# A gated cross-attention block on eight cores: the out-projection and the values product in whole fp32, GpSimd emptied, new orders on TensorE, ScalarE and VectorE

## The chip, the cores and the metric

One Trainium2 chip, eight cores, each running the same program on its own batch element, with no exchange between them. The time is the device time of the slowest core in microseconds, the median of several runs.

## What is computed

```python
x = x + tanh(g_xattn[0]) * xattn(layernorm(x), ctx, ctx, mask, wq, wk, wv, wo)
x = x + tanh(g_ffn[0]) * ffn(layernorm(x), W_gate, W_up, W_down)
# xattn: 32 query heads, 8 key/value heads, head size 128, 128 rows, width 512
q, k = rope(query @ wq), rope(key @ wk);  v = value @ wv
w = softmax(where(mask, q k^T / sqrt(128), -1e9));  out = (w v) @ wo
# ffn: width 1376
h = silu(x W_gate^T) * (x W_up^T);  y = h W_down^T
```

All of it is float32. Per core: x and ctx are 128 x 512, `wq` and `wo` 8 MB each, `wk` and `wv` 2 MB each, the three feed-forward weights 2.8 MB each; some 28 MB of weights pass through each core once.

## The kernel before

**Units.** The weights are cut into units of 128 x 2048 numbers (1 MB). `("kv", p)` is the key and value weights of two heads; `("q", g)` the query weights of head group g (4 query heads that share one key/value head); `("o", g)` the rows of the out-projection for the same group; `("gu", n)` gate and up columns of the feed-forward; `("down", n)` its second product, half a unit. Each is a chain of four chunks k (two for down), a chunk being a 128 x 128 stationary by a 128 x 512 moving operand. The list `units` fixes the order in which SyncE loads them into a ring of `RAW` buffers `raw`. The first six are loaded in quarters ("banks", 256 KB, a semaphore each), the rest in one piece. A load waits until the unit `RAW` places ahead of it has been read to its end.

**Split products.** A whole fp32 product is one matmul of fp32 operands. Most products are split instead: an operand is written as a high part (type fp32r, a copy by ScalarE, `high`, L614) and a low part (the difference, `low`, L841 on VectorE and L1096 on GpSimd), and `product` issues three fp32r matmuls, high by high, low by high, high by low (L351 to L353). `LOW_BY` says who makes the low part of each quarter of a unit. Units in `WHOLE` (the first three: kv 0, q 0, q 1) skip this and go as whole products from `raw` (L409). The values (`take_v`, `split_v`), the transposed probabilities (`take_probs`, `split_probs`) and the attention outputs (`take_outputs`, `split_outputs`) are split as well.

**The chain of one head group g.** Project q g (TensorE); multiply by cosine and sine (`turn_pairs`, VectorE, three instructions, L905 to L907); add the two (`rotate`, GpSimd, L1109); four transposes (`turn_rope`, L434); copy to `q_t` (`take_rope`, L677). Then `scores` (L443), always into the one bank `ps_s`, which waits for the exponentials of g-1; `row_max` on VectorE (mask bound L922, then reduce L925); `exponentials` (ScalarE, four of 128 x 128, L686); `invert_sums`; `normalise` (GpSimd, L1115); four transposes (`turn_probs`, L450); copy and split; `weigh_values` into the one bank `ps_o`, which waits until the outputs of g-1 have been copied; `take_outputs`; `project_out`, accumulated in `ps_acc`.

After group 7's `project_out` comes the second layer norm (`ln_moments`, `centre_rows`, `turn_rows`, `take_rows`), with `keep_clock` matmuls on zeros to bridge it, then the feed-forward: `silu_gate`, `gate_hidden`, `turn_hidden`, `take_hidden`, `split_hidden`, `down`, and `add_ffn` writes the result.

**What sets the order.** Nothing is scheduled by a tool: each engine runs the calls written out by hand for it at the end of its block, strictly in that order. An instruction that waits holds up all that stands behind it on its engine.

Of the kernel before, what the change touches and what calls it, by code (L numbers as in the profile page):

```python
# [9 lines left out]
P = 128  # L10
# [12 lines left out]
RAW = 6  # L23
BY_BANK = 6
UNSPLIT = 3
SPLIT = 5
AHEAD = 3
BEHIND = 3
QUERIES = 4
FW = BANK // 2  # L30
# [5 lines left out]
def gated_cross_attention_block(  # L36
# [65 lines left out]
    WHOLE = units[0:UNSPLIT]  # L102
# [8 lines left out]
    LOW_BY = {"kv": "vvvg", "q": "vgvg", "o": "vgvg", "gu": "vgvg", "down": "vg"}  # L111

    def lows_of(unit, by):

        return [(unit, a, b) for (a, b), e in zip(cut(unit, LOW), LOW_BY[unit[0]]) if e in by]

    split_order = units[len(WHOLE):]
# [19 lines left out]
    with ExitStack() as ctx:  # L137
# [15 lines left out]
        v_hi = sb("v_hi", [P, G, P], F32R)  # L153
        v_lo = sb("v_lo", [P, G, P], F32R)
        pt_hi = sb("pt_hi", [P, 2, HPG * P], F32R)
        pt_lo = sb("pt_lo", [P, 2, HPG * P], F32R)
        ot_hi = sb("ot_hi", [P, 2, HPG * P], F32R)
        ot_lo = sb("ot_lo", [P, 2, HPG * P], F32R)
        hid_hi, hid_lo = pt_hi[:, :, 0:FW], pt_lo[:, :, 0:FW]
# [9 lines left out]
        rope_c = sb("rope_c", [P, 2, HPG, P])  # L169
        rope_s = sb("rope_s", [P, 2, HPG, P])  # L170
# [4 lines left out]
        silu, hid = (t[:, :, 0:2, :].rearrange("p n h r -> p n (h r)") for t in (rope_c, rope_s))  # L175
# [105 lines left out]
        def turn_read(turn):  # L281

            kind, n = turn
            if kind == "x":
                return xn_lo_ok, n + 1
            if kind == "p":
                return pt_lo_ok, n + 1
            if kind == "h":
                return hid_lo_ok, n + 1
            return rope_t_ok, rope_no[turn] + 1  # L290
# [57 lines left out]
        def _(pe):  # L348
# [27 lines left out]
            def project(unit, some=range(KC)):  # L376
# [3 lines left out]
                if 0 in some:  # L380
                    if n >= 2:
# [6 lines left out]
                        if before[0] == "kv":  # L388
                            pe.wait_ge(v_lo_ok, before[1] + 1)
# [63 lines left out]
            def weigh_values(g):  # L453
                pe.wait_ge(pt_lo_ok, g + 1)
                pe.wait_ge(v_lo_ok, g // 2 + 1)
                if g >= 1:
                    pe.wait_ge(ot_lo_ok, g)
                product(ps_o[:, :], (v_hi[:, g, :], v_lo[:, g, :]), (pt_hi[:, g % 2, :], pt_lo[:, g % 2, :]),
                        True, True).then_inc(o_done, 1)

            def project_out(g, some=range(HPG)):
                pe.wait_ge(ot_lo_ok, g + 1)
# [3 lines left out]
                for h in some:  # L466
                    weights_ready(("o", g), h * BANK, (h + 1) * BANK)
                    c = slice(h * P, (h + 1) * P)
# [29 lines left out]
            project(("kv", 0), (0, 1))  # L498
            turn_rows(0)
            project(("kv", 0), (2, 3))  # L500
            project(("q", 0))
            project(("q", 1), (0, 1))
            turn_rope(("kv", 0))
            project(("q", 1), (2, 3))
            turn_rope(("q", 0))
            project(("q", 2), (0, 1))

            scores(0)
            project(("q", 2), (2, 3))
            turn_rope(("q", 1))  # L510
            project(("q", 3))
            project(("kv", 1), (0,))
            turn_rope(("q", 2))
            project(("kv", 1), (1,))
            turn_probs(0)
            project(("kv", 1), (2, 3))

            scores(1)
            turn_rope(("q", 3))
            weigh_values(0)  # L520
            project(("q", 4))
            turn_rope(("kv", 1))
            project(("q", 5))
            project(("kv", 2), (0,))

            scores(2)
            turn_probs(1)
            turn_rope(("q", 4))
            project(("kv", 2), (1, 2, 3))
            turn_rope(("q", 5))  # L530
            project(("q", 6), (0, 1))

            scores(3)
            project(("q", 6), (2, 3))
            project_out(0, (0, 1))
            turn_rope(("kv", 2))
            weigh_values(1)
            project_out(0, (2, 3))
            project(("q", 7), (0,))
            turn_probs(2)  # L540

            scores(4)
            project(("q", 7), (1, 2, 3))
            project(("kv", 3), (0, 1, 2))
            turn_rope(("q", 6))
            project(("kv", 3), (3,))

            scores(5)
            turn_probs(3)
            weigh_values(2)  # L550
            turn_rope(("q", 7))
            project_out(1, (0,))
            turn_rope(("kv", 3))
            project_out(1, (1, 2, 3))
            turn_probs(4)

            scores(6)
            weigh_values(3)
            turn_probs(5)
            project_out(2)  # L560
            weigh_values(4)

            scores(7)
            project_out(3, (0, 1, 2))
            turn_probs(6)
# [678 lines left out]
```

## Time and profile before

| | us |
|---|---|
| median of 3 runs (144.28 to 145.0) | 144.42 |
| profiled execution: span from first to last instruction, slowest core (core 2) | 142.2 |
| span of the eight cores | 136.8 to 142.2 |
| TensorE, VectorE, GpSimd, ScalarE busy | 120.3, 114.6, 100.4, 87.6 |

The profiled execution has no separate total: its span of 142.2 lies 2.2 below the median of the timed runs, which also hold the start and the end of the program. Engines count as busy while an instruction runs, and for VectorE and GpSimd also while it is held up by something inside, so a long instruction need not be a working one. Matmuls are pipelined: a matmul's duration overlaps the next, and what one costs is the distance from its start to the next start. A 128 x 512 whole fp32 matmul leaves two records.

### The profile page before, as it was taken

The page shows a single profiled execution, that of the slowest core. Times are in us where ns is not written, and L with a number is a line of the kernel's source. Part 1 is how long each engine was busy: PE and PEld are TensorE (multiplying, and loading weights), DVE is VectorE, ACT ScalarE, POOL GpSimd, SP SyncE. Part 2 cuts the span into 40 slices and gives each one's busy share as a digit, 9 for nine tenths or more (in the row PEclk, how much of TensorE's full clock was granted, in tenths as well). Part 3 has the DMA queues.
Part 4 walks back from the last instruction along what each step waited for, and adds up shares of the span by engine and source line. Part 5 has one row for each costly group of instructions (what it writes and reads, how often), then busy time and mean ns, then how long its engine had stood idle before and what let it go on. Part 6 is the DMA issues. An engine that isn't in the chain of part 4 may idle for free.

```text
span 142.2 us, 2414 instructions; the slowest of 8 cores (136.8 to 142.2 us)
## 1 busy us (share of the span) xinstructions
PE 120.3 (85%) x544; PEld 87.3 (61%) x544; DVE 114.6 (81%) x165; ACT 87.6 (62%) x179; POOL 100.4 (71%) x74
## 2 busy tenths in 40 slices
PE   5359896599999996999779889999976997899790
PEld 5224342476576674868548678878765775687570
DVE  0021280799999999999999999999999899999942
ACT  4001141969488974979349879999770776867310
POOL 0000203659999999989949999869993999999500
PEclk9999999779999999999999999999999999999999
DMA  1999999999999996799294077684566625550002
GB/s 16 76 379 220 314 243 265 374 329 335 323 318 327 327 355 189 274 290 300 32 383 177 9 265 233 228 288 172 172 270 189 256 81 171 170 191 2 0 0 74
DMA packets 8477, 30.63 MB, mean 215 GB/s; under 512 B 1072, under 2 KB 1968, under 8 KB 6032
## 3 DMA queue, kind: packets, MB, share of 16 engines
q1 hardware_dynamic: 8464, 30.48, 66.4%
q8 instruction: 5, 0.08, 0.2%
q14 instruction: 8, 0.07, 0.1%
HBM read 30.21 MB, written 0.26 MB: 214 GB/s over the span
## 4 chain that ended last, share of the span: by engine, by line
PE 26%; DVE 24%; issue 13%; SPq 13%; DMA 7%; ACT 7%; POOL 6%; DVEq 1%; ACTq 0%; POOLq 0%
DVE w_lo L841 14%; SPq L321 10%; PE bank L351 8%; DMA raw<-in_w_kv 7%; PE bank L353 7%; PE bank L352 7%; ACT w_hi L614 4%; POOL w_lo L1096 2%; DVE rope_c L905 2%; POOL prob L1115 2%; ACT prob L686 2%; DVE bank L922 2%; POOL rotated L1109 1%; DVE rope_s L906 1%; DVE rope_s L907 1%
## 5 line engine op out<-in xcount | busy, mean ns | idle before, releaser
L1096 POOL TENSOR_TENSOR w_lo<-raw,w_hi 128x512 fp32r<-128x512 f32 (+1 forms) x47 | 73.0, 1577 | 3.2 <-ACT w_hi L614 3.2
L841 DVE TENSOR_TENSOR w_lo<-raw,w_hi 128x512 fp32r<-128x512 f32 (+1 forms) x54 | 69.2, 1303 | 4.6 <-ACT w_hi L614 4.5
L614 ACT ACTIVATE w_hi<-raw 128x1024 fp32r<-128x1024 f32 (+3 forms) x57 | 52.4, 958 | 7.4 <-DMA raw<-in_w_q 6.5
L1109 POOL TENSOR_TENSOR rotated<-rope_c,rope_s 128x512 f32<-128x512 f32 (+1 forms) x12 | 15.6, 1296 | 14.4 <-DVE rope_s L907 12.5
L351 PE MATMUL bank<-w_hi,xn_hi 128*128 128x512 f32 (+1 forms) x48 | 20.0, 417 | 4.9 <-DVE w_lo L841 3.2
L353 PE MATMUL bank<-w_hi,xn_lo 128*128 128x512 f32 (+1 forms) x48 | 18.7, 389 | 0.0
L352 PE MATMUL bank<-w_lo,xn_hi 128*128 128x512 f32 (+1 forms) x48 | 18.5, 386 | 0.0
L686 ACT ACTIVATE prob<-bank,nmax 128x128 f32<-128x128 f32 x32 | 11.3, 367 | 7.2 <-DVE nmax L925 7.1
L351 PEld LDWEIGHTS bank<-w_hi,xn_hi 128*128 128x128 f32 x48 | 9.1, 190 | 9.4 <-issue 8.3
L351 PE MATMUL bank<-w_hi,ot_hi 128*128 128x512 f32 x32 | 13.3, 416 | 1.4 <-DVE ot_lo L841 0.8
L1115 POOL TENSOR_TENSOR prob<-prob,rinv 128x512 f32<-128x512 f32 x8 | 11.4, 1429 | 2.6 <-DVE rinv L931 2.6
L353 PE MATMUL bank<-w_hi,ot_lo 128*128 128x512 f32 x32 | 12.6, 392 | 0.0
L352 PE MATMUL bank<-w_lo,ot_hi 128*128 128x512 f32 x32 | 12.5, 391 | 0.0
L353 PEld LDWEIGHTS bank<-w_hi,xn_lo 128*128 128x128 f32 x48 | 9.2, 191 | 1.9
L443 PEld LDWEIGHTS bank<-k_t,q_t 128*128 128x128 f32 x64 | 9.0, 207 | 2.0 <-issue 1.5
L443 PE MATMUL bank<-k_t,q_t 128*128 128x128 f32 x64 | 9.2, 290 | 1.0 <-ACT prob L686 1.0
L352 PEld LDWEIGHTS bank<-w_lo,xn_hi 128*128 128x128 f32 x48 | 9.2, 192 | 1.1
L905 DVE TENSOR_TENSOR rope_c<-bank,tables 128x512 f32<-128x512 f32 (+1 forms) x12 | 7.1, 592 | 3.4 <-PE bank L409 3.4
L1101 POOL TENSOR_TENSOR rstd<-vareps,minus_half 128x1 f32<-128x1 f32 x2 | 1.1, 548 | 12.0 <-DVE vareps L883 12.0
L409 PE MATMUL bank<-raw,c_raw 128*128 128x512 f32 x8 | 5.7, 850 | 3.8 <-DMA c_raw<-in_ctx_t 3.8
L351 PEld LDWEIGHTS bank<-w_hi,ot_hi 128*128 128x128 f32 x32 | 6.0, 188 | 4.4 <-issue 3.5
L841 DVE TENSOR_TENSOR pt_lo<-bank,pt_hi 128x512 fp32r<-128x512 f32 (+2 forms) x14 | 7.8, 558 | 1.1 <-ACT pt_hi L718 0.8
(76 smaller groups left out, 194.1 us busy)
## 6 DMA issues: line engine op xcount, KB each, us to landing
raw<-in_w_o SPq DMA_DIRECT2D x8, 1024.0 KB, 6.1
raw<-in_w_gu SPq DMA_DIRECT2D x5, 1024.0 KB, 5.0
raw<-in_w_q SPq DMA_DIRECT2D x16, 256.0 KB, 10.5
raw<-in_w_q SPq DMA_DIRECT2D x4, 1024.0 KB, 15.0
raw<-in_w_down SPq DMA_DIRECT2D x5, 512.0 KB, 4.5
raw<-in_w_kv SPq DMA_DIRECT2D x8, 256.0 KB, 9.0
raw<-in_w_kv SPq DMA_DIRECT2D x2, 1024.0 KB, 14.5
raw<-in_w_gu_last SPq DMA_DIRECT2D x1, 384.0 KB, 3.4
```

The costliest lines, as they stand in the source:

```text
L321: sp.dma_start(raw[:, n, c], source[unit[0]][unit[1]][:, c]).then_inc(first_in[n][i], 16)
L351: pe.matmul(out_ps, lh, rh, start=first, stop=False)
L352: pe.matmul(out_ps, lh, rl, start=False, stop=False)
L353: return pe.matmul(out_ps, ll, rh, start=False, stop=last)
L443: mm = pe.matmul(ps_s[:, h * P:(h + 1) * P], q_t[:, g % QUERIES, h, :], k_t[:, g, :], start=True, stop=True)
L614: act.activation(piece_of(piece, "hi"), piece_of(piece, "raw"), ACT.Copy).then_inc(w_hi_ok, 1)
L686: e = act.activation(prob[:, g % 2, h, :], ps_s[:, h * P:(h + 1) * P], ACT.Exp, bias=nmax[:, g % 2, h:h + 1], scale=-1.0, accum_out=rsum[: ...
L841: return dve.tensor_tensor(out_lo, whole, f32(hi), ALU.subtract)
L905: dve.tensor_tensor(rope_c[:, n % 2, 0:h, :], ps, over_heads(cos, h), ALU.mult)
L1096: pool.tensor_tensor(piece_of(piece, "lo"), piece_of(piece, "raw"), f32(piece_of(piece, "hi")), ALU.subtract).then_inc(w_lo_pool_ok, 1)
L1109: pool.tensor_tensor(rotated[:, n % 2, 0:h, :], rope_c[:, n % 2, 0:h, :], rope_s[:, n % 2, 0:h, :], ALU.add).then_inc(rotated_ok, 1)
L1115: pool.tensor_tensor(p4, p4, rinv[:, g % 2, :].unsqueeze(2).broadcast_to([P, HPG, S]), ALU.mult).then_inc(prob_ok, 1)
```

## The change

- `NATIVE`: besides kv 0, q 0 and q 1, all eight o units are whole: four fp32 matmuls per unit straight from `raw`, no high or low part, and the outputs are copied once to `ot_whole`.
- Probabilities and values are kept whole: `weigh_values` is one fp32 matmul; `split_probs`, `split_v` and `split_outputs` are no longer called.
- GpSimd makes no low part. VectorE makes all of them, up to 1024 columns in one instruction. `rotate` goes to VectorE, `normalise` to ScalarE as four copies of 128 x 128 with a scale. GpSimd keeps two one-column instructions.
- `turn_pairs` is one instruction that writes both products; `row_max` is cut into `bound_rows` and `row_max`.
- `RAW` 6 to 8, `SPLIT` 5 to 4 (the ring of high and low parts), `AHEAD` 3 to 2: the units' order is now kv0 q0 q1 q2 kv1 q3 q4 kv2 q5 o0 q6 kv3 o1 q7 o2 to o7, while the hand-written loads of the first six are still issued as q 2, q 3, kv 1.
- New orders on TensorE, ScalarE and VectorE.

```diff
-RAW = 6
+RAW = 8
-UNSPLIT = 3
-SPLIT = 5
-AHEAD = 3
+SPLIT = 4
+AHEAD = 2
+NATIVE = [("kv", 0), ("q", 0), ("q", 1), ("o", 0), ("o", 1), ("o", 2), ("o", 3), ("o", 4), ("o", 5), ("o", 6), ("o", 7)]
...
-    LOW_BY = {"kv": "vvvg", "q": "vgvg", "o": "vgvg", "gu": "vgvg", "down": "vg"}
+    WIDE = {"v": 1, "V": 2, "g": 1, "G": 2}
+    LOW_BY = {(kind, n): by for kind, row in {
+        "kv": ("", "VV", "VV", "VV"),
+        "q": ("", "", "VV", "VV", "VV", "VV", "VV", "VV"),
...
             def weigh_values(g):
-                pe.wait_ge(pt_lo_ok, g + 1)
-                pe.wait_ge(v_lo_ok, g // 2 + 1)
+                pe.wait_ge(probs_t_ok, g + 1)
+                pe.wait_ge(values_ok, g // 2 + 1)
                 if g >= 1:
-                    pe.wait_ge(ot_lo_ok, g)
-                product(ps_o[:, :], (v_hi[:, g, :], v_lo[:, g, :]), (pt_hi[:, g % 2, :], pt_lo[:, g % 2, :]),
-                        True, True).then_inc(o_done, 1)
+                    pe.wait_ge(*outputs_read(g - 1))
+                pe.matmul(ps_o[:, :], values[:, g, :], probs_t[:, g % 2, :], start=True, stop=True).then_inc(o_done, 1)
...
+                    if g in WHOLE_OUT:
+                        b = slice(h * BANK, (h + 1) * BANK)
+                        pe.wait_ge(*arrived((("o", g), b.start, b.stop)))
+                        mm = pe.matmul(ps_acc[:, :], ot_whole[:, g % 2, c], raw[:, unit_no[("o", g)] % RAW, b],
+                                       start=False, stop=g == G - 1 and h == HPG - 1)
+                        continue
...
+            def normalise(g):
+                act.wait_ge(rinv_ok, g + 1)
+                for h in range(HPG):
+                    p = act.activation(prob[:, g % 2, h, :], prob[:, g % 2, h, :], ACT.Copy, scale=rinv[:, g % 2, h:h + 1])
+                p.then_inc(prob_ok, 1)
...
-                dve.tensor_tensor(rope_c[:, n % 2, 0:h, :], ps, over_heads(cos, h), ALU.mult)
-                dve.tensor_tensor(rope_s[:, n % 2, 0:h, 0:half], ps[:, :, half:P], over_heads(sin[:, 0:half], h), ALU.mult)
-                dve.tensor_tensor(rope_s[:, n % 2, 0:h, half:P], ps[:, :, 0:half], over_heads(sin[:, half:P], h),
-                                  ALU.mult).then_inc(rope_ok, 1)
+                dve.tensor_tensor(roped[:, n % 2, :, 0:h, :], heads(ps).unsqueeze(1).broadcast_to([P, 2, h, P]),
+                                  tables[:, :, :].unsqueeze(2).broadcast_to([P, 2, h, P]), ALU.mult).then_inc(rope_ok, 1)
...
+            def rotate(unit):
+                n, h = rope_no[unit], rope_heads(unit)
+                dve.wait_ge(rope_ok, n + 1)
...
+                dve.tensor_tensor(rotated[:, n % 2, 0:h, :].rearrange("p h (a r) -> p h a r", a=2), by_cos,
+                                  by_sin[:, :, ::-1, :], ALU.add).then_inc(rotated_ok, 1)
```

ScalarE, from the high parts of q 2's second half (`first_in3`) to the exponentials of group 0. `first_in4_1` is the load of the second quarter of unit 4 or 5: before, unit 4 is q 3 and unit 5 kv 1; in the change unit 4 is kv 1 and unit 5 q 3. Before:

```order
L614 ACTIVATE w_hi<-raw 128x512 [waits first_in4_0]
L632 ACTIVATE bound<-bound 128x128 [waits bound_cmp]
L614 ACTIVATE w_hi<-raw 128x512 [waits first_in4_1]
L614 ACTIVATE w_hi<-raw 128x512 [waits first_in4_2]
L614 ACTIVATE w_hi<-raw 128x512 [waits first_in4_3]
L614 ACTIVATE w_hi<-raw 128x512 [waits first_in5_0]
L686 ACTIVATE prob,rsum<-bank5,nmax 128x128 [waits s_max_ok]
```

and in the change:

```order
L648 ACTIVATE w_hi<-raw 128x512 [waits first_in4_0]
L666 ACTIVATE bound<-bound 128x128 [waits bound_cmp]
L648 ACTIVATE w_hi<-raw 128x512 [waits first_in4_1]
L648 ACTIVATE w_hi<-raw 128x512 [waits first_in4_2]
L710 ACTIVATE q_t<-bank2 128x512 [waits rope_turned]
L648 ACTIVATE w_hi<-raw 128x512 [waits first_in4_3]
L648 ACTIVATE w_hi<-raw 128x512 [waits first_in5_0]
L719 ACTIVATE prob,rsum<-bank5,nmax 128x128 [waits s_max_ok]
```

The exponentials of group 0 now stand behind all four quarters of kv 1, where they stood behind its first quarter alone.

VectorE, from the first mask bound (group 0) to the next. `w_lo` are low parts, `roped` or `rope_c` and `rope_s` the rotation's products. Before:

```order
L922 TENSOR_TENSOR bank5<-bank5,bound 128x512 [waits s_done,bound_ok]
L925 TENSOR_REDUCE nmax<-bank5 128x4 [waits s_bound_ok]
L841 TENSOR_TENSOR w_lo<-raw,w_hi 128x512 [waits w_hi_ok]
L905 TENSOR_TENSOR rope_c<-bank1,tables 128x512 [waits unit_done,rotated_ok]
L906 TENSOR_TENSOR rope_s<-bank1,tables 128x4x64
...
L931 RECIPROCAL rinv<-rsum 128x4 [waits exp_ok]
L841 TENSOR_TENSOR w_lo<-raw,w_hi 128x512 [waits w_hi_ok] x2
```

and in the change:

```order
L953 TENSOR_TENSOR bank5<-bank5,bound 128x512 [waits s_done,bound_ok]
L873 TENSOR_TENSOR w_lo<-raw,w_hi 128x1024 [waits w_hi_ok]
L959 TENSOR_REDUCE nmax<-bank5 128x4 [waits s_bound_ok]
L873 TENSOR_TENSOR w_lo<-raw,w_hi 128x1024 [waits w_hi_ok] x2
L965 RECIPROCAL rinv<-rsum 128x4 [waits exp_ok]
L935 TENSOR_TENSOR roped<-bank1,tables 128x1024 [waits unit_done,rotated_ok]
L953 TENSOR_TENSOR bank5<-bank5,bound 128x512 [waits s_done]
L945 TENSOR_TENSOR rotated<-roped 128x512 [waits rope_ok,rope_turned]
```

A low part now stands between the bound and the row maximum, low parts are twice as wide, and the rotation's sum is there too.

TensorE in the change, from the scores of group 7 to the second layer norm; `L487` is a whole out-projection chunk, `L475` a values product, `L467` four transposes of probabilities. Before, each of these chunks and values products was three rows, L351, L352 and L353.

```order
L460 MATMUL bank5<-k_t,q_t 128x128 x4
L475 MATMUL bank6<-probs_t,values 128x512
L487 MATMUL bank7<-raw,ot_whole 128x512 x5
L475 MATMUL bank6<-probs_t,values 128x512
L467 MATMUL bank4<-idn,prob 128x128 x4
L487 MATMUL bank7<-raw,ot_whole 128x512 x4
L475 MATMUL bank6<-probs_t,values 128x512
L487 MATMUL bank7<-raw,ot_whole 128x512 x10
L374 MATMUL bank5<-silence 128x128 x7
```

Nineteen of the 32 out-projection chunks and three of the eight values products stand behind the last scores.

## Rows read from the trace of the kernel before

**Rows 1.** The page: busy us, share of the span, instructions.

```profile
PE 120.3 (85%) x544; PEld 87.3 (61%) x544; DVE 114.6 (81%) x165; ACT 87.6 (62%) x179; POOL 100.4 (71%) x74
```

**Rows 2.** VectorE's timeline on core 3: start, us, what; second bound, `add_ffn`.

```profile
38.04 0.69 DVE L922 TENSOR_TENSOR bank<-bank,bound 128x512 f32<-128x512 f32 x1
...
133.66 0.88 DVE L872 SCALAR_TENSOR_TENSOR x_out<-bank,gate_tanh,c_raw 128x256 f32<-128x256 f32 x2 [1.45 <-PE bank L353]
```

**Rows 3.** Groups by line and form: count, busy us, mean ns, idle before.

```profile
L1096 POOL TENSOR_TENSOR w_lo<-raw,w_hi 128x512 fp32r<-128x512 f32 x46 | 71.9, 1586 | 3.2 <-ACT w_hi L614 3.2
L841 DVE TENSOR_TENSOR w_lo<-raw,w_hi 128x512 fp32r<-128x512 f32 x53 | 68.5, 1315 | 4.6 <-ACT w_hi L614 4.5
L632 ACT ACTIVATE bound<-bound 128x128 f32<-128x128 f32 x1 | 0.3, 309 | 0.8 <-DVE bound L867 0.8
```

**Rows 4.** VectorE in order of time: start, us, what.

```profile
39.94 0.68 DVE L841 TENSOR_TENSOR w_lo<-raw,w_hi 128x512 fp32r<-128x512 f32 x1
40.54 0.68 DVE L841 TENSOR_TENSOR pt_lo<-bank,pt_hi 128x512 fp32r<-128x512 f32 x1
...
43.48 0.69 DVE L922 TENSOR_TENSOR bank<-bank,bound 128x512 f32<-128x512 f32 x1
...
103.75 4.55 DVE L841 TENSOR_TENSOR w_lo<-raw,w_hi 128x512 fp32r<-128x512 f32 x3
108.22 0.69 DVE L877 BATCH_NORM_STATS2 stats<-bank 128x6 f32<-128x512 f32 x1
...
139.05 0.88 DVE L872 SCALAR_TENSOR_TENSOR x_out<-bank,gate_tanh,c_raw 128x256 f32<-128x256 f32 x2 [1.45 <-PE bank L353]
```

**Rows 5.** TensorE in order of time, for the distance between starts.

```profile
16.69 0.59 PE L409 MATMUL bank<-raw,x_out 128*128 128x512 f32 x1
...
20.12 0.59 PE L409 MATMUL bank<-raw,x_out 128*128 128x512 f32 x1
...
65.99 1.06 PE L443 MATMUL bank<-k_t,q_t 128*128 128x128 f32 x8
66.81 0.48 PE L351 MATMUL bank<-w_hi,xn_hi 128*128 128x512 f32 x1
...
76.78 0.60 PE L434 MATMUL bank<-idn,rotated 128*128 128x128 f32 x4
77.14 0.48 PE L351 MATMUL bank<-w_hi,ot_hi 128*128 128x512 f32 x1
...
93.42 0.40 PE L351 MATMUL bank<-w_hi,ot_hi 128*128 128x512 f32 x1
...
94.11 0.40 PE L351 MATMUL bank<-w_hi,ot_hi 128*128 128x512 f32 x1
```

**Rows 6.** ScalarE in order of time.

```profile
31.67 0.63 ACT L614 ACTIVATE w_hi<-raw 128x512 fp32r<-128x512 f32 x1 [0.77 <-DMA raw<-in_w_kv]
32.29 0.37 ACT L686 ACTIVATE prob<-bank,nmax 128x128 f32<-128x128 f32 x1
...
33.79 1.68 ACT L614 ACTIVATE w_hi<-raw 128x512 fp32r<-128x512 f32 x3
...
37.37 1.06 ACT L614 ACTIVATE w_hi<-raw 128x1024 fp32r<-128x1024 f32 x1 [1.42 <-DMA raw<-in_w_q]
...
92.21 1.28 ACT L637 ACT_TABLE_LOAD   x1
```

**Rows 7.** Windows: us, busy of each engine, granted clock, DMA share, GB/s.

```profile
24.00:26.00 2.00, 0.04 (x1) 0.07 (x1) 0.69 (x1) 1.52 (x4) 0.12 (x1) 1.00 1.02 370
27.00:30.00 3.00, 2.69 (x10) 2.43 (x10) 3.00 (x5) 2.15 (x6) 1.69 (x2) 0.50 1.01 349
...
84.30:101.50 17.20, 17.20 (x85) 13.94 (x83) 16.01 (x23) 15.54 (x34) 15.43 (x12) 1.00 0.68 244
```

**Rows 8.** TensorE around the second layer norm: zeros, then gu 0.

```profile
106.90 1.72 PE L357 MATMUL bank<-silence 128*128 128x128 f32 x14
...
111.17 0.47 PE L351 MATMUL bank<-w_hi,xn_hi 128*128 128x512 f32 x1
```

More of the change, by code:

```diff
@@ L101, in gated_cross_attention_block @@
     BANKED = units[0:BY_BANK]
-    WHOLE = units[0:UNSPLIT]
+    WHOLE = [unit for unit in units if unit in NATIVE]
+    WHOLE_OUT = [g for g in range(G) if ("o", g) in WHOLE]
+    SPLIT_OUT = [g for g in range(G) if ("o", g) not in WHOLE]
     def cut(unit, step):
@@ L554, in _ @@
[L554 to L561, printed above, removed]
+            weigh_values(0)
+            project(("q", 3), (0, 1, 2))
+            turn_rope(("kv", 1))
+            project(("q", 3), (3,))
+            turn_probs(1)
+            project(("q", 4), (0,))
+            scores(2)
+            weigh_values(1)
+            project(("q", 4), (1, 2))
+            turn_rope(("q", 3))
@@ new lines, in _ @@
+            project(("q", 4), (3,))
+            project(("kv", 2), (0, 1))
+            scores(3)
+            project(("kv", 2), (2, 3))
+            turn_probs(2)
+            project(("q", 5), (0,))
+            turn_rope(("q", 4))
+            project(("q", 5), (1,))
+            weigh_values(2)
+            project(("q", 5), (2,))
+            turn_rope(("kv", 2))
+            project(("q", 5), (3,))
+            turn_probs(3)
+            scores(4)
+            project_out(0, (0, 1, 2))
@@ new lines, in _ @@
+            turn_rope(("q", 5))
+            project_out(0, (3,))
+            project(("q", 6), (0, 1, 2))
+            weigh_values(3)
+            scores(5)
+            turn_probs(4)
+            project(("q", 6), (3,))
+            project(("kv", 3))
+            turn_rope(("q", 6))
+            project_out(1, (0,))
+            turn_probs(5)
+            turn_rope(("kv", 3))
+            project_out(1, (1, 2))
+            scores(6)
+            project_out(1, (3,))
+            project(("q", 7), (0, 1))
@@ L741, in _ @@
+            take_outputs(0)
+            take_rope(("q", 2))
+            normalise(1)
+            take_v(1)
+            take_rope(("kv", 1))
             high(("q", 4), (1,))
[L742 removed]
+            take_probs(1)
+            high(("kv", 2))
+            take_outputs(1)
             high(("q", 5), (0,))
+            exponentials(2)
             take_rope(("q", 3))
[L745 removed]
             high(("q", 5), (1,))
[L748 to L749 removed]
@@ L783, in _ @@
-            take_probs(4)
-            high(("o", 3), (1,))
-            take_outputs(3)
-            take_probs(5)
-            exponentials(6)
-            take_v(3)
-            high(("o", 4))
+            take_rope(("kv", 2))
+            high(("kv", 3), (0,))
+            take_probs(3)
+            high(("kv", 3), (1,))
+            high(("q", 7))
+            exponentials(4)
+            take_outputs(2)
+            take_rope(("q", 5))
+            normalise(4)
+            take_probs(4)
@@ L791, in _ @@
+            exponentials(5)
+            normalise(5)
+            take_rope(("q", 6))
+            take_v(3)
+            take_probs(5)
+            take_rope(("kv", 3))
+            take_outputs(3)
+            exponentials(6)
+            normalise(6)
+            take_probs(6)
+            high(("gu", 0), (0,))
+            take_rope(("q", 7))
+            high(("gu", 0), (1,))
             take_outputs(4)
-            high(("o", 5), (0,))
+            high(("gu", 1))
             exponentials(7)
@@ L1051, in _ @@
-            low(("gu", 0))
+            low(("gu", 2))
+            low(("down", 0))
             ln_moments(1, ps_acc[:, :])
```

447 lines of the change are left out of this document (161 added, 286 removed), and 8 rows, old and new, of the table turns.

## The prediction

> **What bounds the kernel now.** I read the page's busy times first [rows 1]: TensorE is busy 120.3 of 142.2 us and VectorE 114.6, so shares alone name no bound. Then the groups by form [rows 3]: VectorE makes 53 low parts of 128 x 512 at a mean of 1.315 us, GpSimd 46 at 1.586. Then VectorE's timeline [rows 4]. The low part at 39.94 has a successor at 40.54, so it cost 0.60; the three at 103.75 took 4.55. The first ran while GpSimd was between two jobs, the three beside GpSimd's own low parts: two engines reading from SBUF stand in each other's way, and more than half of VectorE's 68.5 us in that group is that. Last, the cores. On core 2 the second mask bound starts at 43.48 and `add_ffn` at 139.05 [rows 4]; on core 3, whose weights came earlier, 38.04 and 133.66 [rows 2]. Both stretches last 95.6 us. So from there to the end no core waits for memory: VectorE's line of jobs sets the pace, and the cores differ only in when their first weights land.
>
> **TensorE's prices.** Starts, not durations, count [rows 5]. Three fp32r matmuls take 93.42 to 94.11, 0.69, so a split chunk costs 0.69. A whole fp32 matmul leaves two records; eight records go from 16.69 to 20.12, 0.429 each, so a whole chunk costs 0.86. Four scores cost 0.82, four transposes 0.36. The change turns 32 chunks of `project_out` and 8 values products from split to whole: 40 x 0.17 = 6.8 us more on TensorE. The page "FP8 and Floating Point Precision" of the Trainium skill (TensorE Precision Notes) has true fp32 as four passes through the array; four passes at the 0.23 that one fp32r matmul takes here would be 0.92 a chunk, and the end of attention would come 2.3 us later than in my sum. The row of whole products decides: 0.86.
>
> **VectorE's load.** Gone: 16 low parts of o units, the splits of probabilities, outputs and values (20 instructions of some 0.6 or less), and GpSimd's interference. Added: all other low parts, as 1024-column instructions, and twelve sums of the rotation. One of 1024 costs at most twice 0.60 and, with one start-up saved, I take 1.15; the units from q 2 to down 0 hold 25 of them, 29 us. Rotation products and sums 17.5, bounds and maxima 10, sums' inverses 1: under 60 us between the first bound and the layer norm, where before the 65 us from the second bound to the statistics [rows 4] were full. So VectorE ceases to be the bound, and ScalarE (loses 16 high parts of o units, 15 us; gains 32 copies in `normalise`, 7 to 10 us) does not become it by load. TensorE does.
>
> **Start, up to the second scores.** Loads and their order are unchanged up to q 4. On core 2 the first quarter of kv 1 lands at 31.62 and q 4 at 37.32 (each ended a ScalarE wait [rows 6]); seven quarters in 5.7 us put the last quarter of kv 1 at 34.06. ScalarE's order, before, put the exponentials of group 0 behind the first quarter; now they stand behind the fourth and one quarter of q 3. High parts follow each other at 0.53 (three in 1.68 [rows 6]), the four exponentials take 1.35 (from 32.29 to the high part at 33.79, less the gap). So: 34.1, + 0.53 twice and the copy of q 1 ahead of them, exponentials 35.5 to 36.85. The scores of group 1 need them, since there is one bank: 36.95. TensorE has done q 2 and one chunk of kv 1 by 35.0 and waits 1.9.
>
> **From 36.95 to the end of `project_out` 7.** TensorE has 31 split chunks (21.2 us), 40 whole (34.3), seven scores (5.7), fourteen sets of four transposes (5.0), three of two (0.5): 66.7. Between 84.30 and 101.50 it was busy all 17.2 us [rows 7] with 22 products, one scores, two sets of transposes, 16.7 by the same prices in 13 pieces: 0.04 a switch. Some 62 pieces make 2.8. I then followed the new orders on the three engines, instruction by instruction, with these prices. TensorE finds its operand late for 2.4 us in all: 0.3 at the transposes of probabilities 0 (four copies of `normalise`, bounded above by 0.31 each, the only 128 x 128 scaled copy [rows 3]; I take 0.22 for all but the last, since copies overlap their ends by 0.1), 0.35 at kv 2's first chunk, 0.9 at values product 6, the rest in pieces under 0.15. The 0.9 is ScalarE's: exponentials 7 end at 92.4, the table load (1.28 [rows 6]) comes before the outputs of group 5, which product 6 waits for. End: 36.95 + 66.7 + 2.8 + 2.4 = 108.9. Before, the last chunk ended when the zeros began, 106.9 [rows 8]. **Attention ends 2.0 later.**
>
> **Layer norm.** Before, the statistics started at 108.22, 1.3 after the last chunk, because VectorE was busy with the three low parts that began at 103.75 [rows 4]. Now VectorE has nothing left there, so they start 0.35 after it (estimated: the 0.17 by which a matmul's duration outlasts the distance to the next start [rows 5], and as much for the signal): **0.97 saved.** `take_x_mid` moves ahead of the last `take_rows`, 0.5 us that the first two chunks of gu 0 cover. If that cover is gone, 0.3.
>
> **Feed-forward.** gu 0 started at 111.17 [rows 8], `add_ffn` at 139.05 [rows 4]: 27.9. TensorE's own list is 31 split chunks of full width 21.2, gu 5 1.4, transposes 1.1, 24 switches 1.1, 0.35 to `add_ffn`: 25.2. Low parts for gu 0 to gu 2 and down 0 are ready beforehand, the rest are 11 us of VectorE in 25, alone on the port. **2.7 saved.** The buffers are free in time: gu 3's load starts when o 4 is finished, some 15 us before gu 3 is needed.
>
> **Sum.** 2.0 - 0.97 - 2.7 = -1.67 against a span of 142.2; the 2.2 between span and median stays: 144.42 - 1.67 = **142.8**. GpSimd's leaving is worth much on VectorE and little in time, because TensorE takes the bound over at once with 6.8 us more to do.
>
> **Rivals.**
> *TensorE never late.* My 1.9 and 2.4 of waits are made of several small estimates. If kv 1 lands sooner on the slowest core, or ScalarE is quicker, up to 2.4 goes: 140.4 to 141.8. For it: ScalarE idles before the change and loses load. 0.22.
> *The clock.* TensorE did nothing between 24 and 26 and its granted clock fell to 0.50, 1.2 GHz, for 27 to 30 [rows 7]. In the change it stands still more between 24 and 37: for q 2's low part, for the rotation of q 1, for kv 1, for exponentials 0. If the low level is granted at 36.95 for a stretch of that length, scores 1 and two chunks of kv 1 cost twice, 2.2 more, less 0.4 that the wait for probabilities 0 swallows. 144.6: no change. That TensorE's clock halves when idle is also what "TensorE: Matmul & The Clock Gate" of the Trainium skill says (The HAM clock gate); so far the trace agrees. 0.14.
> *ScalarE's line, the slower side.* `normalise` now stands in ScalarE's strict order between high parts of 0.95 each, and each group passes ScalarE three times (exponentials, scaling, copy). Where TensorE gets to the transposes or the values product before that, it waits. It decides once `normalise` takes over about 1.4 us (0.35 a copy), or one more high part is ahead: 0.5 to 0.7 in six of eight groups, 3.3 us: 146.0, slower. For it: at the probabilities of groups 1 and 7 I find no slack. Against: 0.9 of it at group 5, more at 3 and 6. 0.17.
> *Four equal passes* (the page's rule above, as a mechanism of this kernel): forty whole chunks at four times 0.23; attention ends 2.3 later, 145.1. The eight records at 0.429 speak against. 0.05.
> *The change does not do what it says:* VectorE stays slow without GpSimd, since its 1.3 has another cause (ScalarE's or the loads' traffic). Then VectorE is the bound: 60 us grow by some 25, 160 and more. The 0.60 at 39.94, with ScalarE and the loads running, speaks against. 0.02.
>
> **How the numbers follow.** My case has 0.40, and its own range is 142.0 to 143.6. This measurement can tell 0.5%, 0.7 us, from no change. Faster by more: 0.39 of my case and 0.22 of TensorE never late: 0.61. Within: the clock's 0.14, 0.01 of mine, some of the four passes and of ScalarE's line at half its price, 0.04: 0.19. Slower: 0.20. The range takes in 140.4 and 146.0 and leaves out the 0.02, the worse half of ScalarE's line and an early end of the first rival.
>
> **What would show it.** Right: TensorE busy without gaps over 1 us from 40 to the layer norm; whole chunks at 0.86; VectorE's busy time near 85, with low parts of 1024 at 1.2; GpSimd at nothing; scores 1 near 37; statistics within 0.5 of the last chunk; 25 us from gu 0 to `add_ffn`. Wrong: scores 1 before 36 or after 38; a clock of 0.50 after 37; transposes of probabilities waiting for `normalise` in most groups; waits for weights after 40.

## The result and the profile after

The change takes 147.44 us (median of four runs, 146.74 to 148.43), the kernel before in the same session 144.58: a ratio of 1.0178, 95% interval 1.0142 to 1.0214. It is 2.9 us slower, where 142.8 was forecast. The medians here are of all runs, while the ratios leave out the runs in which the cores of one die were granted a lower clock and took longer. The profiled execution has a span of 145.2 on core 2.

The page of the change, to be held against [rows 1]:

```profile
PE 126.3 (87%) x504; PEld 82.4 (57%) x504; DVE 81.7 (56%) x115; ACT 81.6 (56%) x195; POOL 1.4 (1%) x7
```

VectorE lost 33 us of work and TensorE gained 6.0. The groups by form on core 2, to be held against [rows 3], show the new low parts, the whole chunks (two records each) and the four scalings:

```profile
L873 DVE TENSOR_TENSOR w_lo<-raw,w_hi 128x1024 fp32r<-128x1024 f32 x33 | 39.6, 1219 | 11.5 <-ACT w_hi L648 11.2
L487 PE MATMUL bank<-raw,ot_whole 128*128 128x512 f32 x64 | 29.3, 592 | 0.0
L726 ACT ACTIVATE prob<-prob,rinv 128x128 f32<-128x128 f32 x32 | 10.3, 409 | 1.5 <-DVE rinv L965 1.5
```

**The start.** ScalarE and VectorE on core 2 around the mask bound:

```profile
32.69 0.63 ACT L648 ACTIVATE w_hi<-raw 128x512 fp32r<-128x512 f32 x1 [4.90 <-DMA raw<-in_w_kv]
33.23 0.29 ACT L666 ACTIVATE bound<-bound 128x128 f32<-128x128 f32 x1
33.79 1.39 ACT L648 ACTIVATE w_hi<-raw 128x512 fp32r<-128x512 f32 x2 [0.27 <-DMA raw<-in_w_kv]
...
36.61 0.36 ACT L719 ACTIVATE prob<-bank,nmax 128x128 f32<-128x128 f32 x1
...
37.98 1.68 ACT L648 ACTIVATE w_hi<-raw 128x512 fp32r<-128x512 f32 x3
```

```profile
33.62 0.70 DVE L953 TENSOR_TENSOR bank<-bank,bound 128x512 f32<-128x512 f32 x1 [4.33 <-ACT bound L666]
34.23 1.21 DVE L873 TENSOR_TENSOR w_lo<-raw,w_hi 128x1024 fp32r<-128x1024 f32 x1
35.37 0.68 DVE L959 TENSOR_REDUCE nmax<-bank 128x4 f32<-128x512 f32 x1
```

TensorE on the same core, up to the second scores:

```profile
35.59 0.77 PE L368 MATMUL bank<-w_hi,xn_hi 128*128 128x512 f32 x1 [4.35 <-DVE w_lo L873]
36.15 0.63 PE L369 MATMUL bank<-w_lo,xn_hi 128*128 128x512 f32 x1
...
39.14 0.63 PE L370 MATMUL bank<-w_hi,c_lo 128*128 128x512 f32 x1
39.57 1.59 PE L460 MATMUL bank<-k_t,q_t 128*128 128x128 f32 x8
...
49.64 1.05 PE L460 MATMUL bank<-k_t,q_t 128*128 128x128 f32 x8
```

Read as one chain: ScalarE waits 4.90 for kv 1's first quarter; the mask bound, which needs nothing of it, stands behind it; VectorE waits 4.33 for that bound and only then makes the low part of q 2's second half; TensorE waits 4.35 for that. Then nine fp32r matmuls take from 35.59 to 39.57, 0.43 apart (the first 0.56), where 0.23 is the distance at the full clock [rows 5]. The windows tell the granted clock, the third number from the end of each row (columns as in [rows 7]):

```profile
30.00:34.00 4.00, 1.25 (x7) 0.81 (x5) 0.38 (x1) 1.03 (x3) 0.00 (x0) 0.93 1.01 349
34.00:40.00 6.00, 4.41 (x12) 3.61 (x13) 5.63 (x7) 5.87 (x18) 0.00 (x0) 0.50 1.00 326
40.00:42.00 2.00, 2.00 (x12) 1.82 (x12) 0.73 (x2) 0.82 (x3) 0.00 (x0) 0.83 0.99 332
```

TensorE was busy 1.25 of the 4 us before its clock fell to 0.50, 1.2 GHz. "TensorE: Matmul & The Clock Gate" of the Trainium skill (The HAM clock gate) has the clock halve for an idle TensorE; the trace agrees.

In the kernel before, scores 1 stood behind seven more chunks (q 3 and three of kv 1) and two more sets of transposes, and came at 40.82 (this view is cut off at 41, so it holds only two of the eight records):

```profile
40.82 0.38 PE L443 MATMUL bank<-k_t,q_t 128*128 128x128 f32 x2
```

By the prediction's prices that is 7 x 0.69 + 2 x 0.36 = 5.5 us less ahead of scores 1, and it came 1.25 earlier. The largest part of the rest is the wait of 4.35 above; the nine matmuls at the low clock took 1.9 longer than at 0.23, and against both stand the waits that the kernel before had in this stretch.

**Group 7 and the end.** The table load ahead of the outputs of group 5, the values product that waits for them, and TensorE and VectorE up to the last sum, to be held against [rows 4, 6, 8]:

```profile
96.45 1.28 ACT L671 ACT_TABLE_LOAD   x1
...
97.86 0.58 ACT L741 ACTIVATE ot_whole<-bank 128x512 f32<-128x512 f32 x1
...
98.58 1.10 PE L475 MATMUL bank<-probs_t,values 128*128 128x512 f32 x2 [1.45 <-ACT ot_whole L741]
```

```profile
104.50 8.75 PE L487 MATMUL bank<-raw,ot_whole 128*128 128x512 f32 x20
113.09 1.72 PE L374 MATMUL bank<-silence 128*128 128x128 f32 x14
...
116.60 0.47 PE L368 MATMUL bank<-w_hi,xn_hi 128*128 128x512 f32 x1
```

```profile
113.36 0.70 DVE L909 BATCH_NORM_STATS2 stats<-bank 128x6 f32<-128x512 f32 x1 [9.11 <-PE bank L487]
...
142.13 0.88 DVE L904 SCALAR_TENSOR_TENSOR x_out<-bank,gate_tanh,c_raw 128x256 f32<-128x256 f32 x2 [1.55 <-PE bank L370]
```

VectorE had been idle 9.11 us when the statistics began: the bound has gone to TensorE, as forecast. On core 2, before and after:

| stretch | before | after | difference |
|---|---|---|---|
| start to scores 1 | 40.82 | 39.57 | -1.25 |
| scores 1 to statistics | 67.40 | 73.79 | +6.39 |
| statistics to `add_ffn` | 30.83 | 28.77 | -2.06 |
| sum | 139.05 | 142.13 | +3.08 |

In the middle stretch TensorE had 5.5 of moved work and 6.8 of whole products more to do, and took 6.4 longer: by these prices VectorE's relief is worth some 6 us there. It does not pay for 6.8 unless the work moved behind scores 1 also lets scores 1 come early, and that is what the start withheld.

### The profile page after: what moved, and what is told of

Read it like the earlier page. It is cut to its first block, busy times and chain, and to the rows that moved or that the text cites. A ratio compares the mean times of both kernels' runs of the same rounds, so it can differ in the third digit from the quotient of the medians.

```text
span 145.2 us, 2098 instructions; the slowest of 8 cores (138.2 to 145.2 us)
## 1 busy us (share of the span) xinstructions
PE 126.3 (87%) x504; PEld 82.4 (57%) x504; DVE 81.7 (56%) x115; ACT 81.6 (56%) x195; POOL 1.4 (1%) x7
## 4 chain that ended last, share of the span: by engine, by line
PE 61%; SPq 11%; DMA 10%; ACT 7%; issue 6%; DVE 2%; DVEq 1%; ACTq 0%
PE bank L487 15%; PE bank L368 11%; PE bank L370 10%; PE bank L369 10%; DMA raw<-in_w_kv 10%; SPq L338 8%; PE bank L460 4%; PE bank L475 4%; PE bank L467 3%; ACT w_hi L648 2%; PE bank L451 2%; ACT prob L719 2%; PE bank L500 1%; PE bank L374 1%; ACT ot_whole L741 1%
## 5 line engine op out<-in xcount | busy, mean ns | idle before, releaser
L873 DVE TENSOR_TENSOR w_lo<-raw,w_hi 128x1024 fp32r<-128x1024 f32 (+3 forms) x36 | 41.3, 1167 | 11.7 <-ACT w_hi L648 11.4
L648 ACT ACTIVATE w_hi<-raw 128x1024 fp32r<-128x1024 f32 (+3 forms) x41 | 36.5, 924 | 10.7 <-DMA raw<-in_w_q 5.2
L487 PE MATMUL bank<-raw,ot_whole 128*128 128x512 f32 x64 | 29.3, 592 | 0.0
L487 PEld LDWEIGHTS bank<-raw,ot_whole 128*128 128x128 f32 x64 | 11.5, 190 | 11.1 <-issue 11.0
L935 DVE TENSOR_TENSOR roped<-bank,tables 128x1024 f32<-128x1024 f32 (+1 forms) x12 | 12.5, 1043 | 8.3 <-PE bank L426 6.3
L953 DVE TENSOR_TENSOR bank<-bank,bound 128x512 f32<-128x512 f32 x8 | 5.6, 695 | 10.1 <-PE bank L460 5.8
L726 ACT ACTIVATE prob<-prob,rinv 128x128 f32<-128x128 f32 x32 | 10.3, 409 | 1.5 <-DVE rinv L965 1.5
L475 PE MATMUL bank<-probs_t,values 128*128 128x512 f32 x16 | 8.4, 605 | 1.4 <-ACT ot_whole L741 1.4
L426 PE MATMUL bank<-raw,x_out 128*128 128x512 f32 x16 | 7.9, 606 | 0.9 <-DMA raw<-in_w_q 0.8
L945 DVE TENSOR_TENSOR rotated<-roped 128x512 f32<-128x512 f32 (+1 forms) x12 | 7.2, 598 | 0.7 <-DVE roped L935 0.5
```

The lines of the kernel that those rows point to most:

```text
L426: mm = pe.matmul(to, (c_raw if kind == "kv" else xn)[:, k, :], raw[:, m % RAW, c], start=k == 0, stop=k == KC - 1)
L475: pe.matmul(ps_o[:, :], values[:, g, :], probs_t[:, g % 2, :], start=True, stop=True).then_inc(o_done, 1)
L487: mm = pe.matmul(ps_acc[:, :], ot_whole[:, g % 2, c], raw[:, unit_no[("o", g)] % RAW, b], start=False, stop=g == G - 1 and h == HPG - 1)
L648: act.activation(piece_of(piece, "hi"), piece_of(piece, "raw"), ACT.Copy).then_inc(w_hi_ok, 1)
L873: return dve.tensor_tensor(out_lo, whole, f32(hi), ALU.subtract)
L935: dve.tensor_tensor(roped[:, n % 2, :, 0:h, :], heads(ps).unsqueeze(1).broadcast_to([P, 2, h, P]), tables[:, :, :].unsqueeze(2).broadcast_ ...
```

## Experiments

Below, "scores 1" is the time at which TensorE starts the scores of group 1. From there to the statistics the change takes 73.2 to 74.3 us on every core, whether its scores 1 comes at 32.2 or at 39.6: that stretch is TensorE's. Ratios are to the kernel before, run in the same session (144.4 to 144.7).

| run | us | ratio, 95% interval |
|---|---|---|
| mask bound first | 148.56 | 1.0228, 1.0164 to 1.0292 |
| kv 1 loaded before q 3 | 144.37 | 0.9968, 0.9940 to 0.9995 |
| both | 144.01 | 0.9932, 0.9892 to 0.9971 |
| clock held | 146.86 | 1.0134, 1.0047 to 1.0221 |
| mask bound first, clock held | 148.44 | 1.0271, 1.0219 to 1.0323 |
| table load later | 145.54 | 1.0084, 1.0043 to 1.0125 |
| o 4 to o 7 in parts | 146.61 | 1.0091, 1.0051 to 1.0132 |
| four edits together | 141.57 | 0.9756, 0.9710 to 0.9801 |
| and exponentials 0 earlier | 140.87 | 0.9700, 0.9651 to 0.9748 |
| the same, all o whole | 141.25 | 0.9764, 0.9732 to 0.9795 |
| o 2 to o 7 in parts | 153.83 | 1.0604, 1.0561 to 1.0648 |
| the same, other order | 144.76 | 1.0015, 0.9985 to 1.0044 |

**1. The mask bound ahead of kv 1's first quarter.**

```diff
             high(("q", 2), (2, 3))
+            bound_scores()
             high(("kv", 1), (0,))
-            bound_scores()
```

> The changed kernel with ScalarE's preparation of the mask bound moved ahead of the high part of kv 1's first quarter; nothing else. Theory A (the mask bound stood behind kv 1's load, VectorE's bound of group 0 and the low part of q 2's second half stood behind the mask bound, TensorE behind that): the first bound starts near 30 instead of 33.6, q 2's second half near 31 instead of 35.6, the second scores near 38.0 instead of 39.6, since exponentials 0 are now what they wait for; 1.5 to 2.2 us faster than the change, 145.3 to 145.9. Rival B (kv 1's late landing alone is the bound, the mask's place is not): under 0.5, the second scores stay within 0.5 of 39.6. Rival C (TensorE's low clock is the cost): under 1.

TensorE on core 3 (the kv 1 quarter landed at 31.95), and its windows:

```profile
38.28 2.04 PE L460 MATMUL bank<-k_t,q_t 128*128 128x128 f32 x8 [1.29 <-ACT prob L719]
...
50.41 0.83 PE L460 MATMUL bank<-k_t,q_t 128*128 128x128 f32 x6
```

```profile
34.00:38.00 4.00, 0.94 (x3) 0.48 (x3) 2.45 (x2) 3.99 (x13) 0.00 (x0) 0.89 0.98 329
38.00:42.00 4.00, 3.72 (x13) 3.36 (x14) 2.96 (x5) 2.85 (x9) 0.00 (x0) 0.50 1.00 322
```

The chain is cut: scores 1 waits for the exponentials and no longer for the low part. But TensorE now does its work earlier and stands idle just ahead of scores 1, the low level comes behind it, and scores 1 to scores 2 take 12.1 us instead of 10.1. The four cores that get their weights late start scores 1 at 37.4 to 39.4, those of the change at 38.5 to 39.6. The time did not improve (the two intervals overlap), and the 145.3 to 145.9 expected did not come.

**2. The loads in the order of the work, alone and with the first edit.**

```diff
-            load_banks(("q", 3))
             load_banks(("kv", 1))
+            load_banks(("q", 3))
```

> The changed kernel with the four quarter loads of kv 1 issued before those of q 3 (the order in which the engines now want them); nothing else. Theory A and B both: kv 1's quarters land some 3.2 us earlier, the mask bound, q 2's second half and exponentials 0 with them: second scores near 36, 3 to 3.5 us faster than the change, 144.0 to 144.5. Rival C (clock): under 1.5, as TensorE's idle time in the start stays.

> Both edits. Theory A: the mask first, then the earlier kv 1: second scores near 35, 4 to 4.5 us faster than the change, 143.0 to 143.5. Rival B: no better than the swapped loads alone. If the stretch from the second scores to the end is TensorE's work, as I hold, it lasts 102.5 to 103 us as in the change (from 39.6 to 142.1).

Alone it takes 3.1 us off the change, and the kernel is as fast as before or just faster. On the cores that get their weights late scores 1 starts at 34.9 to 36.3, and the mask bound at 27.7 to 29.7. With the mask bound moved as well it is another 0.4, within the uncertainty, where some 1 was expected: once kv 1 comes first, what stands behind its first quarter is hardly late.

**3. The clock held by products on zeros,** four ahead of scores 0 and twelve behind q 1's transposes.

```diff
+            def hold_clock(products):
+                for _ in range(products):
+                    pe.matmul(ps_o[:, 0:P], silence[:, :], silence[:, :], start=True, stop=True)
...
             project(("q", 1), (3,))
+            hold_clock(4)
...
             turn_rope(("q", 1))
+            hold_clock(12)
```

> The changed kernel with matmuls on zeros in TensorE's two waits of the start: four before the first scores and twelve after the transposes of q 1, into the bank of the values product, which nothing uses yet. Rival C (the granted clock of 1.2 GHz from 34 to 40 is a cost): the clock stays at 1.0 from 32 on, q 2's second half, kv 1's first chunk and the second scores go at full speed; second scores near 38, as exponentials 0 end there; 1.5 to 2.1 us faster, 145.3 to 145.9. Theory A: the wait of 4.4 us before q 2's second half stays, and so at most that gain.

> Theory: putting the mask bound ahead of kv 1's first quarter on ScalarE gave nothing because scores 1, 1.3 us earlier, then ran at the granted clock's low level and the stretch from scores 1 to scores 2 took 12.1 us instead of 10.1. With the zero products added, four ahead of scores 0 and twelve behind the first quarter's rotation, scores 1 starts near 38.3 on the slow cores at a matmul time near 1.1 us, scores 1 to scores 2 takes 10.0, and the time is 145.3 to 145.9, 1.5 to 2 below the change. Rival: scores 1 is bound by the landing of kv 1's last quarter whatever the mask does; then it stays near 39.5 and the time is 146.5 to 147.4.

Without the mask edit the slowest core was granted 1.00 from 32 on and scores 1 took 1.13 there. Its nine matmuls ended early enough for scores 1 to wait 1.30 for the exponentials; but its first quarter of kv 1 came at 33.35, scores 1 at 40.51, and the time, 146.86, can't be told from the change's. With it, the zeros held the clock on some cores only. So the second kernel carries its own comparison. Core 4, then core 6:

```profile
37.86 1.13 PE L464 MATMUL bank<-k_t,q_t 128*128 128x128 f32 x8 [1.29 <-ACT prob L725]
47.88 1.05 PE L464 MATMUL bank<-k_t,q_t 128*128 128x128 f32 x8
```

```profile
39.05 2.04 PE L464 MATMUL bank<-k_t,q_t 128*128 128x128 f32 x8 [0.92 <-ACT prob L725]
51.01 1.05 PE L464 MATMUL bank<-k_t,q_t 128*128 128x128 f32 x8
```

10.0 against 12.0 us, with the same instructions; up to the statistics 73.7 against 75.7. On core 6 the low level lasts from 37.1 to some 43.5 and costs 2 us; on core 0 it ends near 42.2, and scores 1 to scores 2 take 11.0. The kernel's time missed its expectation (148.44, not 145.3 to 145.9): three cores were at the low level at scores 1, which by this comparison is 1 to 2 of the 2.5 to 3.1 missed. The rest was not taken apart.

**4. The table load behind the outputs of group 6.**

```diff
             exponentials(7)
-            bring_table(1, ACT.Silu)
...
             take_outputs(6)
+            bring_table(1, ACT.Silu)
             take_outputs(7)
```

> Theory: the wait of 1.45 us ahead of values product 6 is the table load of Silu standing in front of the outputs of group 5 on ScalarE. With the load moved behind the outputs of group 6 the wait falls under 0.2 us, scores 1 to the statistics falls from 73.8 to about 72.4, and the time is 1.2 to 1.5 below the change (146.0). Rival: another chain is only just behind the table load there (the outputs of group 5 behind their own normalising); then the wait stays over 0.8 and the time within 0.5 of the change. Second rival: the load, now late, holds the first gate's activation; then the statistics come earlier and the stretch from the first gate and up product to the last store grows by up to 1.3.

1.9 us less by the medians and 1.4 by the ratios, whose intervals do not overlap; 1.2 to 1.5 was expected. ScalarE and the values product on core 4: the outputs follow the exponentials at once, and no wait over 0.2 is left at that product.

```profile
97.51 0.37 ACT L719 ACTIVATE prob<-bank,nmax 128x128 f32<-128x128 f32 x1
97.76 0.21 ACT L719 ACTIVATION_READ_ACCUMULATOR prob<-bank,nmax 128x1 f32 x1
97.86 0.61 ACT L741 ACTIVATE ot_whole<-bank 128x512 f32<-128x512 f32 x1
...
103.51 1.28 ACT L671 ACT_TABLE_LOAD   x1
106.57 0.60 ACT L741 ACTIVATE ot_whole<-bank 128x512 f32<-128x512 f32 x1 [1.56 <-PE bank L487]
```

```profile
98.61 1.10 PE L475 MATMUL bank<-probs_t,values 128*128 128x512 f32 x2
```

The load now lies in a stretch in which ScalarE waits anyway.

**5. Units o 4 to o 7 in parts,** their `high`, `low` and `split_outputs` set among the calls of groups 6 and 7.

```diff
-NATIVE = [("kv", 0), ("q", 0), ("q", 1), ("o", 0), ("o", 1), ("o", 2), ("o", 3), ("o", 4), ("o", 5), ("o", 6), ("o", 7)]
+NATIVE = [("kv", 0), ("q", 0), ("q", 1), ("o", 0), ("o", 1), ("o", 2), ("o", 3)]
...
-        "o": ("", "", "", "", "", "", "", ""),
+        "o": ("", "", "", "", "VV", "VV", "VV", "VV"),
```

> Theory: from scores 1 on TensorE is the bound, and whole products cost 0.17 us a chunk more than three passes of high and low parts. With the out-projection's units 4 to 7 in parts again (low parts on VectorE, high parts on ScalarE), TensorE has 16 chunks times 0.17, 2.7 us, less; scores 1 to the statistics falls from 73.8 to about 71 and the time is 2 to 2.7 below the change (144.8 to 145.4). Rival: VectorE or ScalarE then deliver the outputs of groups 4 to 7 late and TensorE waits as long as it saves; the time stays within 0.7 of the change and waits before out-projection units 4 to 7 show over 0.5 us each.

0.8 us less by the medians and 1.3 by the ratios, where 2 to 2.7 was expected. On core 5 of both kernels scores 1 ran at 39.16 and 39.14 and at nearly the same clock; the statistics came at 112.37 in the change and at 111.35 here. 2.7 less work, 1.0 less time: the waits over 0.2 grew from 1.70 (0.26 and 1.44) to 2.85 (0.30, 0.51, 1.78, 0.26), three of the four for `ot_lo`.

**6. The four edits together, and exponentials 0 earlier.**

> Loads of kv 1 ahead of q 3, the mask bound ahead of kv 1's first quarter, the table load behind the outputs of group 6, and out-projection units 4 to 7 in parts, in one kernel. If the causes are separate they add up: the first two together gave 3.4 us, the table about 1.3, the units about 2.3; 147.4 less 7.0 is 140.4, and the range 139.5 to 141.5 is below both kernels. Rival: with less work on TensorE the outputs of the groups arrive too late (ScalarE's line) and the gains overlap; then the time is 142 to 143.5.

141.57: 5.9 below the change, where the single gains were put at 7.0, and 3.1 below the kernel before; it is just above the 139.5 to 141.5 that were expected. Scores 1 on the slowest core comes at 34.89, behind a wait of 3.32 for the exponentials, again at the low clock. Hence:

```diff
-            high(("kv", 1), (3,))
-            high(("q", 3), (0,))
...
             exponentials(0)
+            high(("kv", 1), (3,))
+            high(("q", 3), (0,))
```

> The kernel with all four edits together, and exponentials 0 moved on ScalarE ahead of the high parts of kv 1's last quarter and of q 3's first. Theory: with those edits TensorE's wait of 3.3 us ahead of scores 1 on the slowest core (1.2 to 2.6 on others) is exponentials 0 standing behind the landings of these two quarters; moved ahead of them scores 1 starts near 32 instead of 34.9, and without the idle stretch at the full clock. The time falls from 141.6 to 139.0 to 140.0. Rival: kv 1's last quarter and q 3, landing at 30 and 32.7, are the bound, and TensorE waits for them behind scores 1 as long as it did before; then the time stays within 0.7 of 141.6.

140.87, 0.7 less by the medians, above the 139 to 140 that were expected, and within the uncertainty (the intervals overlap). In the profile the clock no longer falls at scores 1 on the late cores; TensorE waits a little later instead, as the rival said, on core 7 of this kernel:

```profile
33.04 1.05 PE L460 MATMUL bank<-k_t,q_t 128*128 128x128 f32 x8
...
37.28 0.63 PE L467 MATMUL bank<-idn,prob 128*128 128x128 f32 x4 [1.65 <-ACT prob L726]
43.38 0.41 PE L451 MATMUL bank<-idn,rotated 128*128 128x128 f32 x2 [1.37 <-DVE rotated L951]
```

The scalings of group 0 now stand behind kv 1's last and q 3's four quarters. By its median this is the fastest kernel of the study.

**7. How many units in parts?** The same kernel with all eight units whole, and two with o 2 and o 3 in parts as well.

> The kernel with the loads, the mask bound, the table load and exponentials 0 moved, all out-projection units whole as in the change. Against the same kernel with units 4 to 7 in parts this is the price of whole products with nothing else in the way: 16 chunks times 0.17 is 2.7 us, less the waits of 0.51, 0.26 and 0.28 on the low parts of the outputs that the units in parts have, so 1.6 to 2.2 longer. Rival: the units are free as long as VectorE is relieved; then within 0.5.

> The kernel with exponentials 0 moved, with out-projection units 2 and 3 in parts as well. TensorE has 8 chunks times 0.17, 1.4 us, less. Theory: VectorE and ScalarE have room from 70 to 95 us (busy 5.7 to 8.3 of each 10), so scores 1 to the statistics falls by 1.0 to 1.4 and the time by as much against the kernel without it. Rival: ScalarE, busy 8 of 10 there, delivers the outputs late; then waits ahead of the units grow and the time is the same or up to 1 longer.

> Units 2 and 3 in parts again on top of units 4 to 7, in an order of my own making that is mended: in the run before, the outputs of group 3, which wait on ScalarE until out-projection unit 1 is finished, had been put ahead of the high parts of unit 2, and ScalarE stood 2.8 us there with everything behind it. Theory: the order was the fault; now the waits ahead of the values products stay near 0.5 and the time is 139.8 to 141.0, at or just below the 140.9 with units 4 to 7 in parts. Rival: VectorE and ScalarE cannot carry eight more low and high parts from 70 us on, whatever the order; then waits of 1 to 2.5 ahead of the values products stay and the time is over 143.

All whole costs 0.4 us by the medians and 0.9 by the ratios, whose intervals overlap a little, not the 1.6 to 2.2 expected. From scores 1 to the statistics it takes 73.0 us on core 0, the kernel with o 4 to o 7 in parts 71.8 on its core 6, each with a wait of 0.97 or 0.96 for the scalings of group 0. So 1.2 of the 2.7 that TensorE saves is left in the stretch; 1.05 goes into three waits for `ot_lo` (0.51, 0.26 and 0.28), and the rest was not taken apart. With o 2 and o 3 in parts too, the first order was my mistake (the outputs of group 3 on ScalarE ahead of high parts that could have gone). Mended, 9 us came back, but 144.76 is still 3.9 above the kernel with o 4 to o 7 alone in parts. TensorE on core 2 of the mended one:

```profile
88.35 0.63 PE L451 MATMUL bank<-idn,rotated 128*128 128x128 f32 x4 [2.11 <-DVE rotated L954]
92.09 1.10 PE L475 MATMUL bank<-probs_t,values 128*128 128x512 f32 x2 [0.85 <-DVE ot_lo L882]
...
102.19 1.10 PE L475 MATMUL bank<-probs_t,values 128*128 128x512 f32 x2 [1.00 <-DVE ot_lo L882]
112.63 1.06 PE L443 MATMUL bank<-idn,rows 128*128 128x128 f32 x4 [0.95 <-DVE rows L904]
```

The 1.4 saved on TensorE is outweighed by waits that are VectorE's line again. Whether a third order would do better stays open.

## Why the prediction was wrong

It put `add_ffn` at 139.05 - 1.67 = 137.38; it came at 142.13, 4.75 later. Two of its own signs of being wrong came: scores 1 after 38, and a clock of 0.50 after 37. Step by step:

- **The start, missed by 2.62.** Scores 1 was dated 36.95 and came at 39.57. The step that failed is that q 2's second half was taken to be done when kv 1 landed ("TensorE has done q 2 and one chunk of kv 1 by 35.0"). The order of ScalarE's calls shown ahead of the prediction has the mask bound right behind the first quarter of kv 1; the prediction followed the exponentials through it and not the bound, and did not see that in VectorE's new order a low part stands behind the bound's first user. Of the 2.62, some 1.15 is that exponentials 0 ended at 38.0 and not at 36.85, nearly all of it the quarter's landing at 32.69 against 31.67 [rows 6]. The other 1.47 takes two things together, the late low part and the low clock: at 0.23 a matmul the nine would have ended at 37.7, ahead of the exponentials. Run 1 removes the first and run 3 the second, and on the slowest core of either scores 1 starts with the end of the exponentials. Neither made the kernel faster, so that this part is worth 1.47 is read from the trace of the change, and no run shows it as time.
- **The order of the loads,** which the front section states and the prediction used only to date kv 1's last quarter, is the largest single gain that a run found: 3.1 us (run 2). Taking it as given was right for the forecast; that it was the place to look was not said.
- **Scores 1 to the statistics, 73.79 against 72.30.** The wait at values product 6 was foreseen with its cause and under-sized, 1.45 and not 0.9; run 4 confirms the cause. The transposes of probabilities waited 0.26, as forecast. But the waits over 0.2 add up to 1.71 where 2.4 was allowed, so of 113.09 - 39.57 = 73.52 to the last chunk TensorE's own list took 71.8 and not 66.7 + 2.8 = 69.5. Scores 1 (1.34 to the next start, where 0.82 was priced) is 0.5 of that; the other 1.8 is spread over some 62 switches, for which 0.04 each was too little, and waits too short to be listed, and was not taken apart further.
- **The layer norm and the feed-forward.** The statistics came 0.27 after the zeros began (0.35 forecast); gu 0 followed in 3.24 where it took 2.95 before, the 0.3 that was named in case the cover was gone; gu 0 to `add_ffn` took 25.53 against 25.2. Together 28.77 against 28.13.
- **Prices.** A whole chunk at 8.59 / 10 = 0.859 (0.86 forecast); low parts of 1024 at 1.14 from start to start, 34.23 to 35.37 (1.15); VectorE busy 81.7 (near 85). A whole chunk is thus 3.7 times the 0.23 of an fp32r matmul, or four times 0.215. "FP8 and Floating Point Precision" of the Trainium skill (TensorE Precision Notes) has true fp32 as four passes. The trace allows that; what it rules out is the 0.92 that came of giving each pass the price of an fp32r matmul.
- **Rivals.** The clock: the low level did come at the start, on the slowest core from 34 to 40, and it had a part in the 1.47 above and cost 0.5 in scores 1 itself; where it begins later and lasts past scores 1, run 3 shows 1 to 2 us. As the rival told it, from 36.95 and with 144.6, it would be 1.8 of the 4.6 missed. ScalarE's line: the sign came true and the mechanism did not; of the waits for `normalise` only one exceeded 0.2, though a group's scalings take 1.27, close under the 1.4 named. Four passes at 0.23 each, and VectorE staying slow: no (0.859 a chunk; 1.14 for a low part of 1024). TensorE never late: no, it waited most at the start.

So the trade was seen rightly (VectorE's relief against 6.8 us of TensorE) and also who bounds then. The sign was lost in the start, 2.62, where a late landing, one instruction's place in a queue and a low clock came together, and in TensorE's own list, 2.3 longer than its prices, of which 0.7 came back in waits that were shorter than allowed. The last 0.64 came behind the statistics.

## What to carry to other kernels

When an order is rewritten, follow every consumer of each instruction that stands behind a wait for memory, the small ones too: a 0.3 us copy behind a quarter of weights held VectorE and TensorE for over 4 us. When work leaves the path, ask whether the loads come in the order of the new path. And an edit that only moves an idle stretch of TensorE can be paid back by the clock: removing the late bound alone gave nothing, while the loads alone gave 3.1 and both together 3.4.

## What was not expected of the hardware

Neighbouring cores (0 and 1, 2 and 3, 4 and 5, 6 and 7) get their weights at each other's expense. In the change ScalarE took kv 1's first quarter at 26.1 and 31.7, at 32.7 and 27.5, at 27.4 and 32.4, at 27.9 and 32.8 on the four pairs: one core of each is some 5 us later. Elsewhere a pair was nearly even (29.8 and 29.6 on cores 2 and 3 with o 4 to o 7 in parts), but wherever this quarter ended a wait on both cores of a pair, in the seven profiles that load q 3 ahead of kv 1, the two times added up to 57 to 63. Which core is late changes from kernel to kernel. The time is that of the late ones, so a forecast has to start from such a core; what decides who is late was not tried.

With the same instructions one core's clock fell and another's did not, and the one that fell had not been the idler: with the mask first and the zeros added, TensorE on core 4 was busy 1.57 of the 4 us from 34 to 38 and was granted 1.00 in them and in the next 4; on core 6 it was busy 2.09 of them and was granted 0.90, then 0.50 from 38 to 42.
